# Rows of batch 0 copied from SBUF to SBUF, without a trip through DRAM, and the recurrence's loads moved from the start to groups 4 to 6

## The chip, the cores and the metric

One Trainium2 chip, all 8 cores, one program on each. The time is device microseconds of the slowest core. The cores don't exchange data; each gets its own window of the tokens and writes its own part of the output.

## The reference, cut to what matters

Attention with a second-order Taylor feature map, then a gated recurrence, four time- and channel-mixing layers and a feed-forward layer. Only the first stage is touched here:

```
x: [4, 1024, 128]          # batches, tokens, channels
q = (x @ Wq.T) -> [b, 16 heads, t, 16]
k = (x @ Wk.T) -> [b, 16 heads, t, 16]
v = (x @ Wv.T) -> [b, 16 heads, t, 8]
phi(z) = [1, z / 16**0.25, z*z / (4 * sqrt(2)), z_i * z_j / 4 for i < j]
y = causal sum over s <= t of (phi(q_t) . phi(k_s)) v_s
y = y / causal sum over s <= t of (phi(q_t) . phi(k_s))
x = layernorm(x + y @ Wo.T)
```

The kernel uses that phi(q) . phi(k) is 0.5 * ((1 + q.k / 4)^2 + 1): the scores are squared on ScalarE and 1 is added with the causal mask on VectorE.

## The kernel before, in words

**Projections.** Each batch has four parts, numbered 4b to 4b + 3: q and k of heads 0 to 7, q and k of heads 8 to 15. A part is 128 rows (8 heads x 16 features) x 1024 tokens. PE projects it into a PSUM slot (`project`, line 375), ACT rounds it to `att_hi` (`high`, line 496), DVE takes the rest as `att_lo` (`low`, line 532, counted by the semaphore `split`). `PROJECTIONS` is the order of the start: parts 0 and 1, values 0 and 1, parts 2 and 3, values 2 and 3, `before`; each uses one of four PSUM tiles in turn. `values` are copied to `num` by ACT (line 506).

**Stages.** `hi` and `lo` have two buffers each (`STAGES`); part n uses buffer n % 2. `parts_to_dram(n)` (line 329) stores both to the DRAM tensor `parts`; `high(n)` waits until part n - 2 is stored.

**Rows.** The matmul of the scores wants q and k stacked: per pair of heads a row of ones and three blocks of 16 feature rows, [hi, hi, lo] for q and [lo, hi, hi] for k. `rows(g)` (lines 345 and 346) loads them from `parts`, 12 DMAs of 128 KB per group, each 16 partitions x 2 heads x 4 KB. There are two row buffers, for even and odd groups.

**Groups.** The attention runs over 16 groups g = 4b + gi of four heads. A group has 20 blocks of scores (`score`, PE, line 419, a slot of three in turn), each squared by ACT into a ring of `probs` (`square`, line 511), masked by DVE where it crosses the diagonal (`mask`, line 619), and summed with the values by PE (`add_step`, line 449). DVE takes the sums of a group out in two halves early in the next group (`sums_out`, line 593), and `move_sums` (line 165) moves them by 8 DMAs of 32 KB from `y_strips` to `num` and `den`, SBUF to SBUF, on SP; it waits for both halves. After block 9 of groups 0 to 11 a part of the next batch is projected, split and stored; its `high` stands in ACT's order between two squares. From the second batch on, blocks of group 4b + 3 are followed by the attention's output projection and a transpose of the batch before.

**SP's queue.** Everything on SP is in order. Before the loop: inputs, stores of parts 0 and 1, `rows(0)`, `rows(1)`, stores of parts 2 and 3, 14 loads for the recurrence (line 66), two batches of x (line 73). In group g of the loop: a wait for all scores of group g - 1, `rows(g + 1)`, `move_sums(g - 1)`, any load of x, the store of part 4(b + 1) + gi. The first values projection waits on `v_in` for four loads (`wv`, `wv_strips`, `causal`, `count`).

The orders on PE, ACT and DVE are written out by hand; no planner sets them.

Of the kernel before, what the change touches and what calls it, by code (L numbers as in the profile page):

```python
# [10 lines left out]
P = 128  # L11
# [9 lines left out]
HPG = 4  # L21
# [146 lines left out]
def attention(nc, io, keep):  # L168
# [8 lines left out]
    with ExitStack() as ctx:  # L177
# [14 lines left out]
        hi, lo = ([sb(f"{n}{k}", [P, T], F32R) for k in range(STAGES)] for n in ("hi", "lo"))  # L192
# [17 lines left out]
        w_in, v_in = sem("w_in"), sem("v_in")  # L210
# [32 lines left out]
        ROW_DMAS, Y_DMAS = 12, 2 * HPG  # L243
# [68 lines left out]

        @block.sync
        def _(sp):
# [7 lines left out]
            sp.dma_start(wv_strips[:, :, :], io["wv_strips"]).then_inc(v_in, LOADED)  # L322
            sp.dma_start(causal[:, :], io["causal"]).then_inc(v_in, LOADED)
            sp.dma_start(count[:, :], io["count"]).then_inc(v_in, LOADED)
# [6 lines left out]
            def rows(g):  # L331

                b, gi = divmod(g, GROUPS)
                if g < 2:
                    sp.wait_ge(ones_set, 2 * (g + 1))
                PAIR = HPG // 2 * FEAT
                for k, (stacked, twice, once) in enumerate(((q_rows, (0, 1), 2), (k_rows, (1, 2), 0))):
                    n = N_PARTS * b + 2 * (gi // 2) + k
                    sp.wait_ge(parts_out[n % STAGES], 2 * LOADED * (n // STAGES + 1))
# [8 lines left out]
            for n in (0, 1):  # L348
                parts_to_dram(n)
            rows(0)  # L350
            rows(1)
            for n in (2, 3):
                parts_to_dram(n)
            load_recurrence_constants(sp, io, rec)
            for b in range(X_HELD):
                load_x(sp, io, rec, b)
            for g in range(N_GROUPS):
                b, gi = divmod(g, GROUPS)
                if g >= 1:
                    sp.wait_ge(scores_ready, N_BLOCKS * g)  # L360
                    if g + 1 < N_GROUPS:
                        rows(g + 1)
                    move_sums(keep, sp, g - 1, range(HPG), y_moved[(g - 1) % 2])
                if gi == 1 and b >= X_HELD:
                    load_x(sp, io, rec, b)
                if b + 1 < NB:
# [3 lines left out]
        def _(pe):  # L370
# [9 lines left out]
            for use, (kind, n) in enumerate(PROJECTIONS):  # L380
# [8 lines left out]
                elif kind == "values":  # L389

                    if n == 0:
                        pe.wait_ge(v_in, 4 * LOADED)
# [5 lines left out]
                else:  # L398

                    pe.wait_ge(x_scanned, 2 * NB)  # L400
                    for gi in range(GROUPS):
# [6 lines left out]
            def score(g, m):  # L408
# [5 lines left out]
                if m == 0:  # L414
                    pe.wait_ge(rows_in[gi % 2], ROW_DMAS * LOADED * (g // 2 + 1))
# [76 lines left out]
        def _(act):  # L492
            def high(n, source):
                if n >= STAGES:
                    act.wait_ge(parts_out[n % STAGES], 2 * LOADED * (n // STAGES))
                nc.scalar.mul(hi[n % STAGES][:, :], source[:, :], 1.0 if n % 2 else SCALE).then_inc(hi_done, 1)  # L496

            for use, (kind, n) in enumerate(PROJECTIONS):
# [4 lines left out]
                if kind == "parts":  # L503
                    high(n, out)
                else:
# [1496 lines left out]
```

## Time and profile before

| | |
|---|---|
| median of 3 runs | 599.67 us (599.28 to 639.54) |
| the profiled execution: time | 599.56 us |
| its span (slowest core, 3) | 597.7 us |
| spans of the other cores | 583.2 to 596.6 us |
| PE / ACT / DVE / POOL busy, core 3 | 522.1 / 449.1 / 391.4 / 138.4 us |
| row loads from `parts` | 192 DMAs of 128 KB |
| stores to `parts` | 32 DMAs of 512 KB |
| moves of `y_strips` | 128 DMAs of 32 KB |

The span is from the first to the last instruction on one core, and the time is taken around the whole execution. SPq and ACTq are the instructions by which SP and ACT issue DMAs; their duration is that of the issue, not of the transfer. A timeline row merges neighbours of one kind (x6) and ends with the idle time before it and what ended that.

### The profile page before, as it was taken

What the parts mean: (1) busy time and instruction counts of PE and PEld (TensorE: products, weight loads), DVE (VectorE), ACT (ScalarE), POOL (GpSimd) and SP (SyncE); (2) the same over time, 40 slices, a digit from 0 to 9 for tenths busy, and PEclk for the clock granted to TensorE, in tenths of its full rate; (3) what the DMA queues carried; (4) which work ended last, traced back from release to release, by engine and by line L of the source; (5) the groups of instructions that cost most, each with busy time, mean ns of one, the idle gap of its engine ahead of it and who ended that gap; (6) DMA issues with size and microseconds to landing.
All of it is one profiled execution on the core that took longest, in us unless ns stands there. A gap on an engine that the chain in (4) does not pass through costs nothing. (4 is left out here: it accounts for less than half of the span.)

```text
span 597.7 us, 10526 instructions; the slowest of 8 cores (583.2 to 597.7 us)
## 1 busy us (share of the span) xinstructions
PE 522.1 (87%) x3496; PEld 281.0 (47%) x3496; DVE 391.4 (65%) x985; ACT 449.1 (75%) x743; POOL 138.4 (23%) x175
## 2 busy tenths in 40 slices
PE   2956999999999999999999999974799899895865
PEld 1622333333343333343334334442678788774654
DVE  1511444455768546775466659975799999988466
ACT  1444999999989999989999932452589888884545
POOL 8000000000001000010000101923566566555234
PEclk9957999999999999999999989985799999997679
DMA  7899987758776788778771146000000000000000
GB/s 181 213 138 235 197 177 158 150 125 184 167 161 135 127 174 188 166 98 179 115 156 26 20 99 196 2 0 1 1 1 2 1 2 2 2 2 0 0 2 18
DMA packets 22263, 56.75 MB, mean 95 GB/s; under 512 B 6209, under 2 KB 8642, under 8 KB 21954
## 3 DMA queue, kind: packets, MB, share of 16 engines
q1 hardware_dynamic: 22178, 56.03, 45.5%
q8 instruction: 28, 0.46, 0.4%
q14 instruction: 25, 0.20, 0.2%
q10 hardware_dynamic: 32, 0.07, 0.1%
HBM read 34.84 MB, written 17.04 MB: 87 GB/s over the span
## 5 line engine op out<-in xcount | busy, mean ns | idle before, releaser
L511 ACT ACTIVATE att_probs<-att_slot 128x1024 f32<-128x1024 f32 (+2 forms) x320 | 269.2, 997 | 22.3 <-PE att_slot L419 16.0
L619 DVE SCALAR_TENSOR_TENSOR att_probs<-att_probs,att_causal 128x256 f32<-128x256 f32 x192 | 96.3, 512 | 109.7 <-ACT att_probs L511 108.3
L449 PE MATMUL att_sums<-att_probs,att_v_strips 128*32 128x512 f32 (+3 forms) x1536 | 158.8, 502 | 0.9 <-issue 0.6
L419 PE MATMUL att_slot<-att_q_rows,att_k_rows 49*128 49x512 f32 (+3 forms) x768 | 130.7, 409 | 15.3 <-DMA att_k_rows<-parts 7.9
L419 PEld LDWEIGHTS att_slot<-att_q_rows,att_k_rows 49*128 49x128 f32 x768 | 63.6, 189 | 140.4 <-ACT att_probs L511 108.4
L120 POOL TENSOR_TENSOR rec_rstd<-rec_var_eps,rec_neg_half 128x8 f32<-128x8 f32 (+1 forms) x6 | 9.9, 1644 | 362.5 <-DVE rec_var_eps L113 362.5
L449 PEld LDWEIGHTS att_sums<-att_probs,att_v_strips 128*32 128x32 f32 x1536 | 33.8, 108 | 50.5 <-issue 42.3
L496 ACT ACTIVATE att_hi<-att_slot 128x1024 fp32r<-128x1024 f32 x16 | 16.4, 1025 | 26.3 <-PE att_slot L375 17.3
L1285 PE MATMUL mix_ring<-mix_c_xk,mix_from_ck 128*128 128x256 f32 x112 | 29.7, 411 | 6.6 <-DVE mix_c_xk L1594 6.6
L532 DVE SCALAR_TENSOR_TENSOR att_lo<-att_slot,att_hi 128x1024 fp32r<-128x1024 f32 x16 | 19.6, 1225 | 19.7 <-ACT att_hi L496 19.7
L593 DVE TENSOR_TENSOR y_strips<-att_sums,att_before 128x512 f32<-128x512 f32 x32 | 22.0, 686 | 11.2 <-PE att_sums L449 11.2
L1302 PE MATMUL mix_ring<-mix_from_cv,mix_relu 128*128 128x128 f32 x224 | 27.5, 276 | 1.8 <-ACT mix_relu L1445 1.4
L1302 PEld LDWEIGHTS mix_ring<-mix_from_cv,mix_relu 128*128 128x128 f32 x224 | 27.0, 192 | 3.4 <-ACT mix_relu L1445 2.8
L375 PE MATMUL att_slot<-den,att_wq 128*128 128x512 f32 x32 | 18.4, 702 | 10.6 <-DMA att_wk<-in_wkT 10.5
L1285 PEld LDWEIGHTS mix_ring<-mix_c_xk,mix_from_ck 128*128 128x128 f32 x112 | 21.2, 199 | 11.9 <-DVE mix_c_xk L1594 9.4
L1441 ACT ACTIVATE mix_relu<-mix_ring 128x256 f32<-128x256 f32 x56 | 19.8, 378 | 4.2 <-PE mix_ring L1285 4.1
L611 DVE RECIPROCAL att_weight<-den 128x128 f32<-128x128 f32 x24 | 22.7, 945 | 0.0
L1445 ACT ACTIVATE mix_relu<-mix_relu 128x256 f32<-128x256 f32 x56 | 21.8, 419 | 0.4
L1560 DVE TENSOR_SCALAR mix_cm_xn<-stream,mix_cm_moments,mix_cm_rstd 128x128 f32<-128x128 f32 x30 | 18.5, 655 | 1.9 <-POOL mix_cm_rstd L1830 1.1
L871 ACT ACTIVATE rec_gate_forget<-rec_gate_ps_forget,rec_gate_bias 128x512 f32<-128x512 f32 x6 | 4.1, 688 | 20.4 <-PE rec_gate_ps_forget L807 20.4
L1842 POOL TENSOR_TENSOR mix_e_old<-mix_top 128x256 f32<-128x256 f32 x16 | 11.1, 694 | 35.2 <-DVE mix_top L1616 35.2
L1248 PE MATMUL mix_ring<-mix_from_identity,mix_tm_xn 128*128 128x128 f32 x32 | 6.5, 286 | 13.4 <-DVE mix_tm_xn L1560 13.4
(238 smaller groups left out, 861.3 us busy)
## 6 DMA issues: line engine op xcount, KB each, us to landing
att_q_rows<-parts SPq DMA_DIRECT2D x96, 128.0 KB, 4.1
att_k_rows<-parts SPq DMA_DIRECT2D x96, 128.0 KB, 6.7
parts<-att_hi SPq DMA_DIRECT2D x16, 512.0 KB, 3.3
parts<-att_lo SPq DMA_DIRECT2D x16, 512.0 KB, 4.0
den<-in_xT SPq DMA_DIRECT2D x4, 512.0 KB, 9.9
rec_x_in_tok<-in_x SPq DMA_DIRECT2D x4, 512.0 KB, 5.9
num<-y_strips SPq DMA_DIRECT2D x63, 32.0 KB
den<-y_strips SPq DMA_DIRECT2D x63, 32.0 KB
```

Source lines behind the costliest of these rows:

```text
L419: mm = nc.tensor.matmul(slot[:, to:to + queries.stop - queries.start], k_rows[gi % 2][rows, h, keys], q_rows[gi % 2][rows, h, queries], st ...
L449: mm = nc.tensor.matmul(sums[STRIP * h:STRIP * h + STRIP, from_:to], v_strips[:, j, HPG * gi + h, :], probs[i % RING][:, h, from_ - lo_:to ...
L511: nc.scalar.activation(probs_of(m), scores_of(g, m), ACT.Square).then_inc(squared, 1)
L532: nc.vector.scalar_tensor_tensor(lo[n % STAGES][:, :], source[:, :], 1.0 if n % 2 else SCALE, hi[n % STAGES][:, :].bitcast(F32), ALU.mult, ...
L593: nc.vector.tensor_tensor(y_strips[:, gi % 2, halves[a]].rearrange("p (n t) -> p n t", t=P), sums[:, halves[a]].rearrange("p (n t) -> p n ...
L611: nc.vector.reciprocal(weight[:, :], tile_n(den)).then_inc(weight_done, 1)
L619: nc.vector.scalar_tensor_tensor(diag, diag, 1.0, causal[:, None, :].to_broadcast([P, n_heads_of(m), P]), ALU.add, ALU.mult).then_inc(prob ...
L1285: nc.tensor.matmul(bank_of(r, "c_keys", f), w_ck[:, of_layer(r, FFN, f)], of(c_xk, r), start=True, stop=True).then_inc(kk_ready[f], 1)
L1302: mm = nc.tensor.matmul(bank_of(r, "c_values")[:, cols(t)], of(relu[f], r)[:, cols(t)], w_cv[:, of_layer(r, FC * C, f)], start=(f == 0), s ...
L1441: nc.scalar.activation(of(relu[f], r), bank_of(r, "c_keys", f), ACT.Relu).then_inc(relu_done[f], 1)
L1445: nc.scalar.activation(of(relu[f], r), of(relu[f], r), ACT.Square).then_inc(squared[f], 1)
L1560: ins = nc.vector.tensor_scalar(norm["xn"][r % HELD][:, t, :], token_tile(buf, r, t), norm["moments"][r % HELD][:, t, 0:1], norm["rstd"][r ...
```

## The change

- `hi` and `lo` get four buffers; parts 0 to 3 each have their own, and later parts use buffers 0 and 1.
- Parts 0 to 3 are not stored to DRAM. `first_rows(engine, g, k, h)` copies the rows of one of two heads per pair, for q (k = 0) or k (k = 1), from `hi` and `lo` to the row buffers: 6 DMAs of 64 KB, 16 partitions x 4 KB each. A group of batch 0 takes 24 of them instead of 12 DMAs of 128 KB.
- Group 0's are issued by SP (18) and, for `first_rows(act, 0, 1, 0)`, by ACT (6) behind `high(1)`, ahead of the copies of values. Those of groups 1 to 3 are issued by SP where `rows` stood.
- `high(4)` and `high(5)` wait until the rows of groups 0 and 1 have landed, in place of the stores of parts 2 and 3. `high(2)` and `high(3)` no longer wait.
- The recurrence's constants are loaded in group 4 behind its rows and moves, and x of batches 0 and 1 in groups 5 and 6.
- `wv_strips`, `causal` and `count` get a semaphore `strips_in`, so that the first values projection waits for `wv` alone.

```diff
@@ -189,7 +189,9 @@
         count = sb("count", [P, NT])
 
         STAGES = 2
-        hi, lo = ([sb(f"{n}{k}", [P, T], F32R) for k in range(STAGES)] for n in ("hi", "lo"))
+        FIRST_PARTS = 2 * UNITS
+        hi, lo = ([sb(f"{n}{k}", [P, T], F32R) for k in range(FIRST_PARTS)] for n in ("hi", "lo"))
+        stage = lambda n: n if n < FIRST_PARTS else n % STAGES
 
         ROWS = 1 + 3 * FEAT
         TILE_ROWS = P // 2
@@ -207,7 +209,7 @@
         tiles = slots + [sums]
         halves = [slice(n * BANK, (n + 1) * BANK) for n in range(HALVES)]
 
-        w_in, v_in = sem("w_in"), sem("v_in")
+        w_in, v_in, strips_in = sem("w_in"), sem("v_in"), sem("strips_in")
         x_in = [sem(f"x{b}_in") for b in range(NB)]
         const, strips_ready = sem("const"), sem("strips_ready")
         projected, hi_done, split, values_out = sem("projected"), sem("hi_done"), sem("split"), sem("values_out")
@@ -240,7 +242,9 @@
         steps_to = lambda g, i, a: IN_HALF[a] * g + sum(a in halves_of(n) for n in range(i + 1))
         last_block = lambda i, a: max(m for m, (step, half, _) in enumerate(BLOCKS) if (step, half) == (i, a))
 
-        ROW_DMAS, Y_DMAS = 12, 2 * HPG
+        FIRST_ROW_DMAS, ROW_DMAS, Y_DMAS = 24, 12, 2 * HPG
+        rows_to = lambda g: LOADED * sum(FIRST_ROW_DMAS if n < GROUPS else ROW_DMAS for n in range(g % 2, g + 1, 2))
+        PAIR = HPG // 2 * FEAT
 
         keep["sums_read"], keep["last_moved"] = sums_read, last_moved
         keep["sums_moved"] = ((y_moved[0], Y_DMAS * N_GROUPS // 2 * LOADED), (y_moved[1], Y_DMAS * (N_GROUPS // 2 - 1) * LOADED),
@@ -310,6 +314,20 @@
 
         block = ctx.enter_context(nc.Block())
 
+        def first_rows(engine, g, k, h):
+
+            stacked, twice, once = ((q_rows, (0, 1), 2), (k_rows, (1, 2), 0))[k]
+            n = 2 * (g // 2) + k
+            engine.wait_ge(ones_set, min(4, 2 * (g + 1)))
+            engine.wait_ge(split, n + 1)
+            for pair in range(2):
+                start = HPG * FEAT * (g % 2) + PAIR * pair + FEAT * h
+                low, high = (buf[n][start:start + FEAT, :].bitcast(F32) for buf in (lo, hi))
+                rows_of = lambda blk: slice(pair * TILE_ROWS + 1 + FEAT * blk, pair * TILE_ROWS + 1 + FEAT * (blk + 1))
+                for blk in twice:
+                    engine.dma_start(stacked[g % 2][rows_of(blk), h, :].bitcast(F32), high).then_inc(rows_in[g % 2], LOADED)
+                engine.dma_start(stacked[g % 2][rows_of(once), h, :].bitcast(F32), low).then_inc(rows_in[g % 2], LOADED)
+
         @block.sync
         def _(sp):
             sp.dma_start(keep["real"][:, :], io["real"]).then_inc(keep["real_in"], LOADED)
@@ -319,9 +337,9 @@
             sp.dma_start(wv[:, :], io["wvT"]).then_inc(v_in, LOADED)
             for b in range(1, NB):
                 sp.dma_start(x_T[:, b * T:(b + 1) * T], io["xT"][:, b * T:(b + 1) * T]).then_inc(x_in[b], LOADED)
-            sp.dma_start(wv_strips[:, :, :], io["wv_strips"]).then_inc(v_in, LOADED)
-            sp.dma_start(causal[:, :], io["causal"]).then_inc(v_in, LOADED)
-            sp.dma_start(count[:, :], io["count"]).then_inc(v_in, LOADED)
+            sp.dma_start(wv_strips[:, :, :], io["wv_strips"]).then_inc(strips_in, LOADED)
+            sp.dma_start(causal[:, :], io["causal"]).then_inc(strips_in, LOADED)
+            sp.dma_start(count[:, :], io["count"]).then_inc(strips_in, LOADED)
 
             def parts_to_dram(n):
                 sp.wait_ge(split, n + 1)
@@ -331,12 +349,14 @@
             def rows(g):
 
                 b, gi = divmod(g, GROUPS)
-                if g < 2:
-                    sp.wait_ge(ones_set, 2 * (g + 1))
-                PAIR = HPG // 2 * FEAT
+                if g < GROUPS:
+                    for h in range(2):
+                        for k in range(2):
+                            first_rows(sp, g, k, h)
+                    return
                 for k, (stacked, twice, once) in enumerate(((q_rows, (0, 1), 2), (k_rows, (1, 2), 0))):
                     n = N_PARTS * b + 2 * (gi // 2) + k
-                    sp.wait_ge(parts_out[n % STAGES], 2 * LOADED * (n // STAGES + 1))
+                    sp.wait_ge(parts_out[n % STAGES], 2 * LOADED * ((n - FIRST_PARTS) // STAGES + 1))
                     for pair in range(2):
                         here = slice(HPG * FEAT * (gi % 2) + PAIR * pair, HPG * FEAT * (gi % 2) + PAIR * (pair + 1))
                         low, high = (parts[n, part, here].rearrange("(h f) t -> f h t", f=FEAT) for part in (1, 0))
@@ -345,15 +365,10 @@
                             sp.dma_start(stacked[gi % 2][rows_of(blk), :, :].bitcast(F32), high).then_inc(rows_in[gi % 2], LOADED)
                         sp.dma_start(stacked[gi % 2][rows_of(once), :, :].bitcast(F32), low).then_inc(rows_in[gi % 2], LOADED)
 
-            for n in (0, 1):
-                parts_to_dram(n)
-            rows(0)
+            first_rows(sp, 0, 0, 0)
+            first_rows(sp, 0, 0, 1)
+            first_rows(sp, 0, 1, 1)
             rows(1)
-            for n in (2, 3):
-                parts_to_dram(n)
-            load_recurrence_constants(sp, io, rec)
-            for b in range(X_HELD):
-                load_x(sp, io, rec, b)
             for g in range(N_GROUPS):
                 b, gi = divmod(g, GROUPS)
                 if g >= 1:
@@ -361,8 +376,12 @@
                     if g + 1 < N_GROUPS:
                         rows(g + 1)
                     move_sums(keep, sp, g - 1, range(HPG), y_moved[(g - 1) % 2])
+                if g == 4:
+                    load_recurrence_constants(sp, io, rec)
                 if gi == 1 and b >= X_HELD:
                     load_x(sp, io, rec, b)
+                elif g in (5, 6):
+                    load_x(sp, io, rec, g - 5)
                 if b + 1 < NB:
                     parts_to_dram(N_PARTS * (b + 1) + gi)
 
@@ -389,7 +408,7 @@
                 elif kind == "values":
 
                     if n == 0:
-                        pe.wait_ge(v_in, 4 * LOADED)
+                        pe.wait_ge(v_in, LOADED)
                     else:
                         pe.wait_ge(x_in[n], LOADED)
                     for t in range(NT):
@@ -398,6 +417,7 @@
                 else:
 
                     pe.wait_ge(x_scanned, 2 * NB)
+                    pe.wait_ge(strips_in, 3 * LOADED)
                     for gi in range(GROUPS):
                         mm = nc.tensor.matmul(out[:, gi * NB * NT:(gi + 1) * NB * NT], wv_strips[:, gi, :], x_before[:, :],
                                               start=True, stop=True)
@@ -412,7 +432,7 @@
                 slot = slot_of("block", N_BLOCKS * g + m)
                 slot_free(pe, "block", N_BLOCKS * g + m)
                 if m == 0:
-                    pe.wait_ge(rows_in[gi % 2], ROW_DMAS * LOADED * (g // 2 + 1))
+                    pe.wait_ge(rows_in[gi % 2], rows_to(g))
                 for one_of, h in enumerate((0, 1) if heads == ALL else (heads.start,)):
                     for n, rows in enumerate(row_tiles):
                         to = n * BANK + one_of * (BANK // 2)
@@ -491,9 +511,12 @@
         @block.scalar
         def _(act):
             def high(n, source):
-                if n >= STAGES:
-                    act.wait_ge(parts_out[n % STAGES], 2 * LOADED * (n // STAGES))
-                nc.scalar.mul(hi[n % STAGES][:, :], source[:, :], 1.0 if n % 2 else SCALE).then_inc(hi_done, 1)
+                if n >= FIRST_PARTS + STAGES:
+                    act.wait_ge(parts_out[n % STAGES], 2 * LOADED * ((n - FIRST_PARTS) // STAGES))
+                elif n >= FIRST_PARTS:
+                    for g in range(2):
+                        act.wait_ge(rows_in[g], rows_to(g))
+                nc.scalar.mul(hi[stage(n)][:, :], source[:, :], 1.0 if n % 2 else SCALE).then_inc(hi_done, 1)
 
             for use, (kind, n) in enumerate(PROJECTIONS):
                 out = tiles[use % len(tiles)]
@@ -502,6 +525,8 @@
                 act.wait_ge(projected, use + 1)
                 if kind == "parts":
                     high(n, out)
+                    if n == 1:
+                        first_rows(act, 0, 1, 0)
                 else:
                     nc.scalar.copy(flat(batch_tiles(num, n)), out[:, :]).then_inc(values_out, 1)
 
@@ -529,7 +554,7 @@
 
             def low(n, source):
                 dve.wait_ge(hi_done, n + 1)
-                nc.vector.scalar_tensor_tensor(lo[n % STAGES][:, :], source[:, :], 1.0 if n % 2 else SCALE, hi[n % STAGES][:, :].bitcast(F32),
+                nc.vector.scalar_tensor_tensor(lo[stage(n)][:, :], source[:, :], 1.0 if n % 2 else SCALE, hi[stage(n)][:, :].bitcast(F32),
                                                ALU.mult, ALU.subtract).then_inc(split, 1)
 
             def scan_inputs(b):
@@ -553,7 +578,7 @@
                     if n + 2 < NB:
                         scan_inputs(n + 2)
                 else:
-                    dve.wait_ge(v_in, 4 * LOADED)
+                    dve.wait_ge(strips_in, 3 * LOADED)
                     dve.wait_ge(projected, use + 1)
                     for gi in range(GROUPS):
                         ins = nc.vector.tensor_tensor(before[:, gi, :].rearrange("p (b n) -> p b n", n=NT),
```

## Rows read from the trace of the kernel before

**Rows 1.** Spans and mean granted clock of single cores.

```profile
core 3: 597.7 us, clock 0.936
...
core 5: 583.2 us, clock 0.959
```

**Rows 2.** Line 593 on core 3, then core 5: count, ns min/median/max, first and last start.

```profile
L593 DVE TENSOR_TENSOR y_strips<-att_sums,att_before x32: 682/684/692, 65.1 to 345.8; 128x512 f32<-128x512 f32 x32
...
L593 DVE TENSOR_TENSOR y_strips<-att_sums,att_before x32: 682/684/692, 54.4 to 335.0; 128x512 f32<-128x512 f32 x32
```

**Rows 3.** Waits of core 3 up to 70 us: total us, times, longest.

```profile
PE att_slot L419 <- DMA att_k_rows<-parts: 7.9, 1, 7.9
ACT att_hi L496 <- DMA parts<-att_lo: 6.4, 1, 6.4
```

**Rows 4.** Timeline of core 3, all engines: start, us, instruction, idle before.

```profile
28.50 0.48 DVE L559 TENSOR_TENSOR att_before<-att_slot,att_count 128x32 f32<-128x32 f32 x4 [0.34 <-PE att_slot L402]
...
36.34 1.65 PE L419 MATMUL att_slot<-att_q_rows,att_k_rows 49*128 49x512 f32 x6 [7.95 <-DMA att_k_rows<-parts]
...
37.17 6.58 ACT L511 ACTIVATE att_probs<-att_slot 128x1024 f32<-128x1024 f32 x8 [8.45 <-PE att_slot L419]
...
53.30 1.02 ACT L496 ACTIVATE att_hi<-att_slot 128x1024 fp32r<-128x1024 f32 x1 [6.45 <-DMA parts<-att_lo]
...
65.15 0.69 DVE L593 TENSOR_TENSOR y_strips<-att_sums,att_before 128x512 f32<-128x512 f32 x1 [0.69 <-PE att_sums L449]
```

**Rows 5.** Timeline of core 5 (three rows), then of core 4.

```profile
32.06 1.65 PE L419 MATMUL att_slot<-att_q_rows,att_k_rows 49*128 49x512 f32 x6 [5.27 <-DMA att_k_rows<-parts]
...
44.14 1.02 ACT L496 ACTIVATE att_hi<-att_slot 128x1024 fp32r<-128x1024 f32 x1 [1.57 <-PE att_slot L375]
...
54.39 0.69 DVE L593 TENSOR_TENSOR y_strips<-att_sums,att_before 128x512 f32<-128x512 f32 x1 [0.74 <-PE att_sums L449]
...
48.98 1.02 ACT L496 ACTIVATE att_hi<-att_slot 128x1024 fp32r<-128x1024 f32 x1 [5.25 <-DMA parts<-att_lo]
...
63.01 0.69 DVE L593 TENSOR_TENSOR y_strips<-att_sums,att_before 128x512 f32<-128x512 f32 x1 [1.87 <-PE att_sums L449]
```

**Rows 6.** Stretches of core 3: engines busy, then PE's granted clock, DMA share, GB/s.

```profile
55.60:58.00 2.40, 2.36 (x12) 0.70 (x12) 0.58 (x1) 2.08 (x3) 0.00 (x0) 0.50 0.89 130
...
28.50:34.00 5.50, 0.00 (x0) 0.00 (x0) 1.39 (x8) 0.22 (x1) 0.00 (x0) 0.62 1.05 138
...
346.80:351.00 4.20, 4.20 (x11) 2.35 (x12) 1.54 (x3) 1.93 (x2) 0.00 (x0) 0.59 0.25 49
```

**Rows 7.** SP's issues at the start, core 3.

```profile
16.59 0.33 SPq L329 DMA_DIRECT2D parts<-att_hi  x1
...
19.35 0.32 SPq L329 DMA_DIRECT2D parts<-att_hi  x1
...
39.49 9.08 SPq L66 DMA_DIRECT2D rec_state<-in_in_c  x1
```

**Rows 8.** SP's issues in groups 1 to 3, core 3.

```profile
62.68 0.80 SPq L345 DMA_DIRECT2D att_q_rows<-parts  x2
63.52 0.42 SPq L346 DMA_DIRECT2D att_q_rows<-parts  x1
...
77.74 0.55 SPq L329 DMA_DIRECT2D parts<-att_hi  x1
...
99.77 0.78 SPq L345 DMA_DIRECT2D att_q_rows<-parts  x2
```

**Rows 9.** The moves of sums (line 165), core 3: ns min/median/max, first and last.

```profile
L165 SPq DMA_DIRECT2D den<-y_strips x63: 624/625/1757, 72.4 to 350.3; - x63
L165 ACTq DMA_DIRECT2D num<-y_strips x1: 1202/1202/1202, 346.9 to 346.9; - x1
L165 ACTq DMA_DIRECT2D den<-y_strips x1: 637/637/637, 348.1 to 348.1; - x1
```

**Rows 10.** The first reader of the last moves (line 899), core 3.

```profile
L899 DVE RECIPROCAL den<-den x4: 1744/1744/1753, 352.8 to 360.9; 128x256 f32<-128x256 f32 x4
```

## The prediction

> **What bounds the kernel now.** I read the spans of the cores first [rows 1]: the slowest, core 3, runs 597.7 us, core 5 only 583.2. Second come the first and last sums_out (line 593) of the two [rows 2]: 65.1 to 345.8 on core 3, 54.4 to 335.0 on core 5, intervals of 280.7 and 280.6 us. So the attention keeps one pace once group 1 is under way, and the 10.7 us between the two cores arise before the first sums_out. Behind the last one core 3 has 597.7 - 345.8 = 251.9 us, core 5 has 248.2; the change touches nothing there. What counts is therefore what ends before the first sums_out, and any new wait in groups 1 to 6.
>
> Core 3's waits up to 70 us [rows 3] show two on a DMA: the first score on k rows, 7.9 us, and high(4) on the stores of parts, 6.4 us. The timeline [rows 4] places them: first score at 36.34, high(4) at 53.30, first sums_out at 65.15. On core 5 [rows 5] these stand at 32.06, 44.14 and 54.39, and there high(4) waits for no DMA.
>
> From high(4) to the first sums_out core 5 takes 54.39 - 44.14 = 10.25 us, core 3 takes 65.15 - 53.30 = 11.85 and core 4 63.01 - 48.98 = 14.03 [rows 4, 5]. Behind its pause core 3's PE had a granted clock of 0.50, the lower level (1.2 GHz) [rows 6]. A wait there costs its length and 1.6 to 3.8 us more.
>
> **Part 1: the store and reload of batch 0 go.** The first row copy needs only the split of part 0 and can go where the first store went, at 16.59 [rows 7]. Eight stores leave SP. In return a group's rows are 24 DMAs of 16 partitions x 4 KB (65.5 KB) instead of 12 of twice that; the bytes are equal.
>
> The decisive term is p, the time from one of these issues on SP to the next. The trace has no copy of this form. Row loads from DRAM give the low end: 0.42 us and 0.045 between [rows 8], 0.465. The y_strips moves are SBUF to SBUF too, over 8 partitions: at least 0.624 in all 126 on SP [rows 9], 0.667 with the pause between. I take 0.667, the row nearest in kind. The high end: if the 0.20 above a DRAM load comes once per 8 partitions, 0.865. Landing: the last move was issued at 350.3 and its reader began at 352.8 [rows 9, 10], so 2.5 us.
>
> The transfer should keep pace with 0.667: row loads alone in the queue moved 138 GB/s at a full DMA share [rows 6], 0.475 us for 65.5 KB, and the moves' 49 GB/s took a quarter of the DMA share [rows 6].
>
> Rows(0): SP issues 18 copies, ACT the other 6. SP's last is issued at 16.59 + 17 x 0.667 = 27.9 and lands at 30.4. ACT's six start at the second split, 19.3 (the second store went at 19.35 [rows 7]); ACT's only moves took 1.20 and 0.64 us [rows 9], so 1.20 + 5 x 0.667 = 4.5 us, to 23.9. Queued behind them on ACT are the two copies of values, high(2), high(3) and two more copies, each about 1.0, as high(4)'s 1.02 [rows 4]. PE waits for the first copy at 24.9, then runs values(2), values(3) and before to about 29.8; before_done follows at 30.4, against 28.50 + 0.48 = 28.98 now [rows 4]. So ACT's issues delay the projections by 1.4 us, hidden while rows(0) lands no earlier than 30.4. The first score comes at 30.5 instead of 36.34.
>
> Splitting v_in lets PE go a little earlier into values(0), which the later waits hide. The four stages cost only SBUF.
>
> **Part 2: high(4) gets another releaser.** It overwrites stage 0, so it waits for all of rows(0) and rows(1), 42 copies on SP. The last starts at 16.59 + 41 x 0.667 = 43.9 and lands at 46.4. Without that wait ACT would be ready at 41.0: first score 30.5, 0.8 to the first square, and 46.85 - 37.17 = 9.7 to the end of the tenth (53.30 less its 6.45 of idle [rows 4]). So ACT still waits 5.4 us, with PE's slots and DVE's low(4) behind it, and the clock is lost as now; but high(4) is at 46.4 instead of 53.3, **6.9 us earlier**. First sums_out 58.2.
>
> **Part 3: SP in groups 1 and 2.** Two groups last 99.77 - 62.68 = 37.1 us, by the row loads that open them [rows 8]. In group 1 SP now issues rows(2), 24 x 0.667 = 16.0, then moves(0), 8 x 0.667 = 5.3, then the stores of parts(5), twice 0.55 and the pauses, 1.2 [rows 8]: 22.5 us, where a group gives it 18.55. Rows(3) starts 22.5 after group 1's start, its last copy at 22.55 + 23 x 0.667 = 37.9, landed at 40.4; group 3's first score needs it at 37.1. That is **a new wait of 3.3 us**, with ACT and DVE behind PE, and 1.6 of clock as on core 3 above: +4.9. Moves(0) and moves(1) are needed two groups later and parts(5) by high(7): no wait. From group 4 on the rows are DRAM loads again, 12 x 0.465 = 5.6 us, and SP catches up in group 3.
>
> **Part 4: the recurrence's loads move.** rec_state's issue took 9.08 us behind a full queue [rows 7]. These loads now come in group 4 behind rows(5) and moves(3), which end about 14 us into it: 14 x 0.465 = 6.5 us, to 21, and then the stores of parts(8). If the 9 us come along, 30 and 31, rows(6) is issued by 37 and lands near 40, where 37.1 is due: 0 to +3. I take 0, since no backlog of 24 row loads and four stores stands before it there. w_in and x(0) are first used in group 7. A gain beyond part 2 from their leaving the start is excluded: high(4)'s releaser no longer queues with them.
>
> **Sum.** -6.9 + 3.3 + 1.6 + 0 = -2.0 us. The profiled execution took 599.56 with its span of 597.7, and the median of three runs is 599.67, so the trace stands for them: 599.56 - 2.0 = **597.6**. As a function of p the same terms are 41p - 34.2 (high(4)) and 47p - 26.45 (group 3), together 88p - 60.65: zero at p = 0.689, just above my value.
>
> **The rivals.** *A, the forecast*, p from 0.64 to 0.70: -4.3 to +1.0, and up to 2.2 more for each pause if the clock behaves as on core 4. Its own range is 594 to 603; chance 0.45.
>
> *B, quick issue, slower transfer*: SP needs 0.465, but three copies in a row read the same 16 partitions, and lack the overlap of row loads. Midway between 0.475 and 0.667, 0.57 us each: high(4) at 19.1 + 41 x 0.57 = 42.5, 10.8 earlier, and rows(3) lands before 37.1, since SP starts it in time: 588.8. For it: an issue costs 0.42 or 0.33 whatever the size [rows 7, 8]; against it stand the 126 moves. The Trainium skill, page "SBUF — State Buffer", section "Door 1: The DMA port swizzle", holds that DMA bandwidth depends on the SBUF ports reached, and measured 104 GB/s for 16 adjacent partitions; by it a copy takes an estimated 0.63 us and B would end at 591.2. The 138 GB/s of the row loads lies above that figure. Chance 0.20.
>
> *C, dear issue, the slow side*: a copy over 16 partitions costs SP more than one over 8. It decides at PE's first score of group 3, from p = 0.689 on; from 0.834 high(4) is late as well. At 0.865 it is +15.5, 615.1. For it: the price rose with SBUF on both sides, and nothing shows it independent of partitions; against it: row loads over 16 partitions and stores over 128 cost alike. Chance 0.20, a little over half of it beyond +12.
>
> *D, all hidden*: p = 0.465 with the transfers keeping pace. Rows(1) has landed at 38.2, before ACT asks, and group 3 is on time. From first score to sums_out core 5 took 22.3 us: 30.5 + 22.3 = 52.8, -12.3, 587.2. Chance 0.10.
>
> *E*: A, and group 4 late by the 3 us of part 4: up to 602. Chance 0.05.
>
> **The numbers.** 597.6, range 588 to 611, from between B and D to the middle of C. A measurement of this kernel tells about 2% from no change, so the bounds are 587.7 and 611.7. Faster 0.07 (D, mostly), slower 0.13 (C beyond the bound and mishaps), the same 0.80.
>
> **What the changed profile would show.** Right: issues of rows from att_hi and att_lo 0.62 us each; first score near 30.5; high(4) near 46.4, released by a DMA of rows; first sums_out near 58; 285.5 us from the first to the last of them, the 4.9 in front of group 3's first score. Wrong: issues of 0.43 (B, D) or above 0.7 (C); high(4) without a wait; a wait in group 1 or 2, or behind the recurrence's loads in groups 5 to 7. It fails most easily in p, where 0.1 us is worth 8.8.

## The result, and the profile after

Before the median was 598.74 us (596.58 to 646.90, 15 runs), after it 600.82 us (598.22 to 625.37, 15 runs). The ratio is 1.0039, with a 95% interval of 1.0025 to 1.0053: the change costs 2.1 to 2.3 us, where 2.0 less had been forecast. Ratios and intervals here, and in the experiments, leave out the executions in which one die was disturbed.

The profiled execution took 600.24 us. The spans of four cores, with the granted clock; the rows of before are [rows 1]:

```profile
core 0: 598.4 us, clock 0.944
...
core 3: 593.6 us, clock 0.953
core 4: 597.5 us, clock 0.936
core 5: 591.2 us, clock 0.955
```

Core 0 is now the slowest and core 3 a middling one. The first and last sums_out (line 618 in the changed kernel, 593 in the one before) of core 0, then of core 4, against [rows 2]:

```profile
L618 DVE TENSOR_TENSOR y_strips<-att_sums,att_before x32: 682/683/692, 59.3 to 347.4; 128x512 f32<-128x512 f32 x32
...
L618 DVE TENSOR_TENSOR y_strips<-att_sums,att_before x32: 681/683/693, 60.7 to 345.6; 128x512 f32<-128x512 f32 x32
```

The interval is 288.1 us on core 0 and 284.9 on core 4; over the eight cores it is 284.7 to 288.1, median 285.5, where it had been 280.5 to 280.7. Behind the last sums_out core 0 has 598.4 - 347.4 = 251.0 us, within the 248 to 252 of before. So the time was won ahead of the first sums_out and lost again behind it. The waits of core 0 up to 70 us (total us, times, longest), against [rows 3]:

```profile
ACT num L531 <- issue: 7.4, 1, 7.4
...
ACT att_hi L519 <- DMA att_k_rows<-att_lo: 5.8, 1, 5.8
...
PE att_slot L439 <- DMA att_k_rows<-att_lo: 3.6, 1, 3.6
...
PE att_slot L415 <- ACT num L531: 2.5, 1, 2.5
```

The kinds are the old ones with a new releaser: k rows 3.6 us where it was 7.9, high(4) 5.8 where it was 6.4. (The old figures are core 3's.) New are ACT's 7.4 us ahead of its first copy of values, of which its six DMA issues take 5.6, and PE's 2.5 behind that copy. The timeline of core 0 places the points, against [rows 4]; the last row is group 3's first score:

```profile
29.61 1.22 PE L439 MATMUL att_slot<-att_q_rows,att_k_rows 49*128 49x512 f32 x6 [3.59 <-DMA att_k_rows<-att_lo]
...
45.66 1.02 ACT L519 ACTIVATE att_hi<-att_slot 128x1024 fp32r<-128x1024 f32 x1 [5.84 <-DMA att_k_rows<-att_lo]
...
59.34 0.69 DVE L618 TENSOR_TENSOR y_strips<-att_sums,att_before 128x512 f32<-128x512 f32 x1 [1.52 <-PE att_sums L469]
...
98.37 0.80 PE L439 MATMUL att_slot<-att_q_rows,att_k_rows 49*128 49x512 f32 x2 [3.63 <-DMA att_k_rows<-att_lo]
```

That last wait, 3.63 us, is the new one of part 3. It stands between 3.1 and 3.9 us on seven cores and at 1.9 on core 4. SP's issues on the same core, against [rows 7, 8]; ACT's first issues, against [rows 9], are the last three rows:

```profile
13.51 1.22 SPq L328 DMA_DIRECT2D att_q_rows<-att_hi  x2
14.78 0.59 SPq L329 DMA_DIRECT2D att_q_rows<-att_lo  x1
...
18.52 2.57 SPq L328 DMA_DIRECT2D att_q_rows<-att_hi  x2
...
43.12 0.59 SPq L329 DMA_DIRECT2D att_k_rows<-att_lo  x1
...
56.27 1.16 SPq L328 DMA_DIRECT2D att_q_rows<-att_hi  x2
...
72.79 0.71 SPq L165 DMA_DIRECT2D num<-y_strips  x1
...
79.28 2.24 SPq L328 DMA_DIRECT2D att_q_rows<-att_hi  x2
...
95.80 0.59 SPq L329 DMA_DIRECT2D att_k_rows<-att_lo  x1
...
14.64 1.25 ACTq L328 DMA_DIRECT2D att_k_rows<-att_hi  x2
15.93 0.61 ACTq L329 DMA_DIRECT2D att_k_rows<-att_lo  x1
16.57 2.34 ACTq L328 DMA_DIRECT2D att_k_rows<-att_hi  x2
```

The 42 issues of rows(0) and rows(1) run from 13.51 to 43.12 + 0.59 = 43.71, rows(2) begins at 56.27, the moves behind it at 72.79, rows(3) at 79.28, 23.0 us after rows(2), and ends at 95.80 + 0.59 = 96.39. Single issues take 0.59, but some take much longer, such as 2.57 for two on SP and 2.34 for two on ACT. Per copy that makes 0.719 us at the start, 0.685 in group 1 and 0.713 in group 2; over the cores 0.661 to 0.719, 0.662 to 0.702 and 0.680 to 0.716.

Last, PE's granted clock behind the pause of high(4), core 0 and then core 3 of the changed kernel (columns as in [rows 6]):

```profile
54.00:56.00 2.00, 2.00 (x14) 0.83 (x6) 0.00 (x0) 1.29 (x2) 0.00 (x0) 0.50 0.00 0
...
54.00:56.00 2.00, 2.00 (x20) 0.80 (x22) 0.56 (x1) 1.76 (x2) 0.00 (x0) 1.00 0.00 0
```

In the same 2 us one core is at the lower level and the other at the upper. From high(4) to the first sums_out core 0 takes 59.34 - 45.66 = 13.7 us, core 3 11.7. Over all eight cores this stretch goes with the time that PE spent at the lower level in it: about 3 us on core 5 (11.2 us in all), 7 on cores 1, 2, 3 and 7 (11.7 to 12.5), 10 on cores 0, 4 and 6 (13.6 to 14.0).

### The profile page after: what moved, and what is told of

The parts are those of the page before. It is cut to its first block and busy times, and to the rows that moved or that the text cites. A ratio compares the mean times of both kernels' runs of the same rounds, so it can differ in the third digit from the quotient of the medians.

```text
span 598.4 us, 10576 instructions; the slowest of 8 cores (591.2 to 598.4 us)
## 1 busy us (share of the span) xinstructions
PE 520.4 (87%) x3496; PEld 278.5 (47%) x3496; DVE 390.3 (65%) x985; ACT 448.9 (75%) x743; POOL 138.6 (23%) x175
## 5 line engine op out<-in xcount | busy, mean ns | idle before, releaser
L469 PE MATMUL att_sums<-att_probs,att_v_strips 128*32 128x512 f32 (+3 forms) x1536 | 162.5, 512 | 0.9 <-issue 0.6
L439 PE MATMUL att_slot<-att_q_rows,att_k_rows 49*128 49x512 f32 (+3 forms) x768 | 132.1, 414 | 13.9 <-DMA att_k_rows<-att_lo 7.2
L469 PEld LDWEIGHTS att_sums<-att_probs,att_v_strips 128*32 128x32 f32 x1536 | 34.2, 110 | 52.6 <-issue 44.2
L1310 PEld LDWEIGHTS mix_ring<-mix_c_xk,mix_from_ck 128*128 128x128 f32 x112 | 21.1, 199 | 12.7 <-DVE mix_c_xk L1619 10.2
L1867 POOL TENSOR_TENSOR mix_e_old<-mix_top 128x256 f32<-128x256 f32 x16 | 11.1, 696 | 35.4 <-DVE mix_top L1641 35.4
```

The source lines that it names most:

```text
L439: mm = nc.tensor.matmul(slot[:, to:to + queries.stop - queries.start], k_rows[gi % 2][rows, h, keys], q_rows[gi % 2][rows, h, queries], st ...
L469: mm = nc.tensor.matmul(sums[STRIP * h:STRIP * h + STRIP, from_:to], v_strips[:, j, HPG * gi + h, :], probs[i % RING][:, h, from_ - lo_:to ...
L1310: nc.tensor.matmul(bank_of(r, "c_keys", f), w_ck[:, of_layer(r, FFN, f)], of(c_xk, r), start=True, stop=True).then_inc(kk_ready[f], 1)
```

## The experiments

"After" in the edits is the changed kernel; lines left out are marked by three dots, among them the counts and semaphores that follow from an edit. Each comparison is with runs of the kernel before on the same chip.

**Two groups copied.** Groups 2 and 3 load their rows from DRAM again.

```diff
+        COPIED = 2
...
-                if g < GROUPS:
+                if g < COPIED:
                     for h in range(2):
                         for k in range(2):
                             first_rows(sp, g, k, h)
                     return
...
             rows(1)
+            for n in (2, 3):
+                parts_to_dram(n)
```

> The changed kernel, but only groups 0 and 1 get their rows by SBUF copies; parts 2 and 3 are stored behind rows(1) and rows(2) and rows(3) are the old loads from DRAM. Theory 1 (24 issues of about 0.65 us per group on SP make group 3's rows late, and the clock falls in that pause): the wait in front of group 3's first score is gone, first to last sums_out is 280.6 us again, the first sums_out stays near 58, and the time is 4 to 7 us below the changed kernel, about 594.5. Theory 2 (the copies as such disturb later groups): an interval above 283 stays. Theory 3 (the start gains nothing on the slowest core): the interval is 280.6 but the time is that of the kernel before, 598.7.

Median 595.16 us, ratio 0.9933 (0.9913 to 0.9954). The wait in front of group 3 is gone on every core; the interval is back at 280.4 to 281.8 on all eight (core 0 first, then core 4):

```profile
L623 DVE TENSOR_TENSOR y_strips<-att_sums,att_before x32: 682/684/693, 62.4 to 343.1; 128x512 f32<-128x512 f32 x32
...
L623 DVE TENSOR_TENSOR y_strips<-att_sums,att_before x32: 682/685/692, 57.2 to 337.9; 128x512 f32<-128x512 f32 x32
```

Theory 1 holds. Measured against the same kind of reference, after is 1.0039 / 0.9933 = 1.0107 of this kernel: group 3's lateness costs about 6.4 us (4.9 to 7.9 by the two intervals), and the start gains 0.67%, 4.0 us (2.8 to 5.2). The last of the eight first sums_out stands at 62.4 here, on core 0, which reached high(4) 1.1 us later than core 7 and took 15.0 us from there against its 13.8.

**Sixteen copies.** In groups 2 and 3 one copy of the doubled high block is left out, so those scores lack it.

```diff
-                for blk in twice:
+                for blk in (twice if g < 2 else twice[:1]):
...
```

> The changed kernel with 16 instead of 24 copies for each of groups 2 and 3 (the second high block is left out, so those scores lack it). Theory 1 (SP's issue time): SP needs 16 x 0.65 + 5.3 + 1 = 17 us in group 1, less than the 18.6 of a group, so no wait stands in front of group 3, the interval is 280.6 and the time 4 to 7 us below the changed kernel. Theory 2 (transfer time of the copies): a third less data helps as well, so this run alone does not tell them apart; read it beside the run with half the bytes.

Median 594.81 us, ratio 0.9929 (0.9908 to 0.9950); interval 280.4 to 281.7. SP's issues on core 0, rows(2), moves(0), rows(3):

```profile
53.70 0.52 SPq L328 DMA_DIRECT2D att_q_rows<-att_hi  x1
54.27 0.59 SPq L329 DMA_DIRECT2D att_q_rows<-att_lo  x1
...
65.01 0.71 SPq L165 DMA_DIRECT2D num<-y_strips  x1
...
72.90 0.55 SPq L328 DMA_DIRECT2D att_q_rows<-att_hi  x1
...
82.38 0.59 SPq L329 DMA_DIRECT2D att_k_rows<-att_lo  x1
```

Rows(3) begins 72.90 - 53.70 = 19.2 us after rows(2), not 23.0, and its last copy is issued 28.7 us after that start, not 39.5: nothing waits.

**Half the bytes in groups 2 and 3.** All 24 copies, with 512 of 1024 tokens each; the rest of those rows keeps its old content.

```diff
+                here = slice(0, T if g < 2 else T // 2)
-                low, high = (buf[n][start:start + FEAT, :].bitcast(F32) for buf in (lo, hi))
+                low, high = (buf[n][start:start + FEAT, here].bitcast(F32) for buf in (lo, hi))
...
```

> The changed kernel with all 24 copies for groups 2 and 3, each with 512 of 1024 tokens (2 KB per partition; the rest of the rows is left as it was). Theory 1 (SP's issue time): issues stay at 0.59 to 0.62 us, the wait in front of group 3's first score stays at 3 to 4 us, less at most the 0.3 us that the last copy's transfer is shorter and the sporadic longer issues, and the time is that of the changed kernel within 1.5 us. Theory 2 (transfer time, ports of the 16 partitions): with half the bytes the wait is gone and the time is 4 to 7 us lower.

Median 601.64 us, ratio 1.0048 (1.0018 to 1.0078), which is after's. Rows(3) on SP, core 0, and then group 3's first score on PE:

```profile
80.33 2.25 SPq L329 DMA_DIRECT2D att_q_rows<-att_hi  x2
82.63 0.59 SPq L330 DMA_DIRECT2D att_q_rows<-att_lo  x1
83.26 1.22 SPq L329 DMA_DIRECT2D att_q_rows<-att_hi  x2
...
96.02 0.59 SPq L330 DMA_DIRECT2D att_k_rows<-att_lo  x1
...
98.12 0.53 PE L440 MATMUL att_slot<-att_q_rows,att_k_rows 49*128 49x512 f32 x2 [3.25 <-DMA att_k_rows<-att_lo]
```

The issues take what they took with twice the bytes, the long one of 2.25 for two included, and the wait is 3.25 us (3.0 to 4.3 over the cores). With the run before, this settles group 3: the number of issues on SP decides, not the bytes.

**Half the bytes in groups 0 and 1.** The same for the first two groups; a memset over all partitions, of the same length, sets the other half to ones.

```diff
+                here = slice(0, T // 2 if g < 2 else T)
-                low, high = (buf[n][start:start + FEAT, :].bitcast(F32) for buf in (lo, hi))
+                low, high = (buf[n][start:start + FEAT, here].bitcast(F32) for buf in (lo, hi))
...
-                nc.gpsimd.memset(buf[0:TILE_ROWS + 1, :, :].bitcast(F32), 1.0).then_inc(ones_set, 1)
+                nc.gpsimd.memset(buf[:, :, :].bitcast(F32), 1.0).then_inc(ones_set, 1)
```

> The changed kernel with half the tokens in the copies of groups 0 and 1 (the other half of those rows holds ones from a wider memset) and whole copies in groups 2 and 3. Theory 1 (SP's issue time sets the first score and high(4), and the longer issues at the start come from ACT issuing beside SP): SP's 42 issues again take 0.66 to 0.72 us each, high(4) comes at most 1 us earlier, the time is that of the changed kernel within 1.5 us. Theory 2 (the longer issues at the start are a full queue, so transfers set the pace there): 0.63 to 0.65 us each, high(4) 2 to 4 us earlier and the time 2 to 4 lower.

Median 598.38 us, ratio 0.9984 (0.9968 to 1.0000), 0.55% or 3.3 us below after's. SP's first issues on core 0:

```profile
14.30 1.22 SPq L329 DMA_DIRECT2D att_q_rows<-att_hi  x2
15.56 0.59 SPq L330 DMA_DIRECT2D att_q_rows<-att_lo  x1
16.20 1.23 SPq L329 DMA_DIRECT2D att_q_rows<-att_hi  x2
...
20.05 1.23 SPq L329 DMA_DIRECT2D att_q_rows<-att_hi  x2
```

The long issues at 15 to 21 us are gone on this core though ACT issues beside SP as before (one of 2.31 us for two stays, at 27.65), and ACT's own six take 3.8 us instead of 5.6. Over the cores the 42 issues take 0.634 to 0.667 us each, and high(4)'s median is 44.1 instead of 45.4. The transfers point to the reason. This is the stretch from 18 to 21 us on core 0 of the changed kernel, and then of this one (the last two columns are DMA share and GB/s):

```profile
18.00:21.00 3.00, 0.82 (x2) 0.00 (x0) 0.00 (x0) 0.70 (x1) 0.00 (x0) 1.00 0.98 101
...
18.00:21.00 3.00, 3.00 (x8) 1.10 (x6) 1.07 (x2) 0.60 (x1) 0.00 (x0) 1.00 0.46 102
```

Two queues that each issue a copy of 65.5 KB every 0.64 us ask for an estimated 205 GB/s; 101 were moved, at a DMA share of 0.98. With half the bytes they ask for 102, and 102 were moved at 0.46. So at the start theory 2 holds: the transfers set the pace while both queues issue. In size it holds in part: high(4) came 1.3 us earlier and not 2 to 4 (2.1 when counted from SP's first copy, whose start scatters by 2 to 4 us between the cores), and where the rest of the 3.3 us was won is not shown.

**All of group 0 on SP.** ACT's six copies go back to SP.

```diff
             first_rows(sp, 0, 0, 1)
+            first_rows(sp, 0, 1, 0)
             first_rows(sp, 0, 1, 1)
...
-                    if n == 1:
-                        first_rows(act, 0, 1, 0)
```

> The changed kernel with ACT's six copies issued by SP. Theory 1 (one interval p for all): six more issues on SP put the last copy of rows(0) and of rows(1) 6 x 0.65 = 3.9 us later, the first score near 33 and high(4) near 49.5, and the time 3 to 5 us above the changed kernel, about 604.5. Theory 2 (SP and ACT delay each other's issues while both issue, and the sporadic longer issues on SP come from that): the copies on SP keep 0.64 apart, the first score is at most 2 us later and the time within 2 us of the changed kernel.

Median 603.72 us, ratio 1.0072 (1.0043 to 1.0102). SP on core 1, the first and the last of rows(0) and rows(1), and its first score:

```profile
14.22 1.20 SPq L328 DMA_DIRECT2D att_q_rows<-att_hi  x2
...
44.07 0.58 SPq L329 DMA_DIRECT2D att_k_rows<-att_lo  x1
...
31.01 1.65 PE L440 MATMUL att_slot<-att_q_rows,att_k_rows 49*128 49x512 f32 x6 [5.72 <-DMA att_k_rows<-att_lo]
```

48 full copies take 14.22 to 44.65, 0.634 each, with no long issue up to 30 us; from 18 to 21 us the eight cores moved 100 to 109 GB/s at a DMA share of 0.62 to 0.68. Over the cores SP's part takes 30.6 us at the median, in the changed kernel 28.8: ACT's six issues save SP not 6 x 0.64 = 3.8 us but 1.8. The whole got 0.33%, 2 to 3 us, slower, at the edge of what the two intervals can tell: a result between the two theories.

**The recurrence's loads back at the start.**

```diff
             rows(1)
+            load_recurrence_constants(sp, io, rec)
+            for b in range(X_HELD):
+                load_x(sp, io, rec, b)
...
-                if g == 4:
-                    load_recurrence_constants(sp, io, rec)
...
```

> The changed kernel with the recurrence's loads back at the start, behind rows(1). Theory 1 (they are off every path in either place, since high(4) now waits for copies issued before them): same time within 1.5 us, high(4) and the wait of group 3 unchanged. Theory 2 (their move is a gain of its own): 2 us or more slower, with high(4) or the store of part 4 late.

Median 600.78 us, ratio 1.0024 (1.0006 to 1.0042), against after's 1.0039 (1.0025 to 1.0053): no difference that can be told. SP on core 1:

```profile
47.56 0.43 SPq L66 DMA_DIRECT2D rec_state<-in_in_c  x1
...
57.14 1.15 SPq L328 DMA_DIRECT2D att_q_rows<-att_hi  x2
```

rec_state's issue takes 0.43 us where it took 9.08 [rows 7], now that the 24 row loads and four stores no longer stand ahead of it. Group 1's rows(2) begins at 57.14 and waits for nothing of this.

**The loads moved, nothing else**, in the kernel before.

```diff
-            load_recurrence_constants(sp, io, rec)
-            for b in range(X_HELD):
-                load_x(sp, io, rec, b)
...
+                if g == 4:
+                    load_recurrence_constants(sp, io, rec)
...
```

> The kernel before, with the recurrence's loads moved to groups 4 to 6 and nothing else. Theory 1 (the stores of parts 2 and 3, for which high(4) waits, are late behind two groups of row loads and not because of the recurrence's loads): high(4) stays near 50, the time within 2 us of before. Theory 2 (their many small packets hold back the stores that were issued just before them): high(4) falls to 42 to 46, as on the one core of before that had no wait, the first sums_out to 54 to 57, and the time is 5 to 7 us lower, about 593: then the cheap half of the change holds the gain.

Ratio 0.9992 (0.9970 to 1.0014), theory 1. High(4) has a median of 48.4 over the cores, so these loads had held the stores up by a microsecond or so at most. Core 2:

```profile
51.72 1.02 ACT L497 ACTIVATE att_hi<-att_slot 128x1024 fp32r<-128x1024 f32 x1 [4.67 <-DMA parts<-att_lo]
```

**The kernel before once more**, for a second profile.

> The kernel before once more, for a second profile of all eight cores. Theory 1 (the 6.9 us of part 2 failed since one core's high(4), the latest of eight at 53.3, was taken for all): the median of high(4) over the cores is again 49 to 50.5 and its latest 51 to 54, on another core than 3. Theory 2 (core 3 is always the late one): core 3 is again latest by over 1 us.

Time 599.33 us. High(4) on cores 3, 5 and 7:

```profile
51.94 1.02 ACT L496 ACTIVATE att_hi<-att_slot 128x1024 fp32r<-128x1024 f32 x1 [6.71 <-DMA parts<-att_lo]
...
52.21 1.02 ACT L496 ACTIVATE att_hi<-att_slot 128x1024 fp32r<-128x1024 f32 x1 [6.79 <-DMA parts<-att_lo]
...
43.35 1.02 ACT L496 ACTIVATE att_hi<-att_slot 128x1024 fp32r<-128x1024 f32 x1 [2.61 <-DMA parts<-att_lo]
```

The median is 49.3, the latest 52.21, on core 5, and the first sums_out stands between 53.1 (core 7) and 65.7 (core 3). Both profiles of before agree: the first sums_out spreads over 11 to 13 us between the cores, and the slowest core is the one where it comes last. Theory 1 holds by core 5. That core 3 is second, 0.3 us behind, and has the last first sums_out again is chance: in 53 executions of the kernel before, core 3 alone was the slowest in 3.

**A fifth stage.** The version with two groups copied, and buffers of its own for part 4.

```diff
-        hi, lo = ([sb(f"{n}{k}", [P, T], F32R) for k in range(FIRST_PARTS)] for n in ("hi", "lo"))
+        hi, lo = ([sb(f"{n}{k}", [P, T], F32R) for k in range(FIRST_PARTS + 1)] for n in ("hi", "lo"))
-        stage = lambda n: n if n < FIRST_PARTS else n % STAGES
+        stage = lambda n: n if n < FIRST_PARTS else 0 if n % 2 else FIRST_PARTS
...
-                elif n >= FIRST_PARTS:
+                elif n == FIRST_PARTS + 1:
                     for g in range(2):
                         act.wait_ge(rows_in[g], rows_to(g))
```

> The version with groups 0 and 1 copied and groups 2 and 3 from DRAM (595.2 us), with a fifth pair of stage buffers for part 4, so that high(4) waits for no DMA. Theory 1 (what is left at the start is high(4)'s wait of 5 to 6 us plus PE's clock lost in it, and the slowest core is the one that loses most of the clock, 14 to 15 us from high(4) to the first sums_out against 10.3 without a pause): high(4) at 41, the first sums_out at 51 to 53 on all cores instead of 54.8 to 62.4, and the time 6 to 9 us lower, about 587.5. Theory 2 (the pause of high(4) costs only its length, the rest of the spread is from elsewhere): 3 to 5 us lower.

Median 588.03 us, ratio 0.9811 (0.9786 to 0.9836). Core 1's high(4), then its first sums_out:

```profile
42.57 1.02 ACT L524 ACTIVATE att_hi<-att_slot 128x1024 fp32r<-128x1024 f32 x1 [0.66 <-PE att_slot L399]
...
52.82 0.69 DVE L623 TENSOR_TENSOR y_strips<-att_sums,att_before 128x512 f32<-128x512 f32 x1 [0.75 <-PE att_sums L474]
```

High(4) waits for PE only, at 40.5 to 44.2, and from there to the first sums_out every core takes 10.2 or 10.3 us. In "two groups copied" that took 11.6 to 15.0. The ratio fell by another 1.2%, 7 us, for one wait of 5 to 6 us: theory 1.

**One group copied.** Rows(0) by copies; all four parts are stored, and rows(1) to rows(3) load from DRAM. High(4) waits for rows(0) and part 0's store alone.

```diff
+            for n in (0, 1):
+                parts_to_dram(n)
             rows(1)
+            for n in (2, 3):
+                parts_to_dram(n)
...
                 elif n >= FIRST_PARTS:
-                    for g in range(2):
-                        act.wait_ge(rows_in[g], rows_to(g))
+                    act.wait_ge(rows_in[0], rows_to(0))
+                    act.wait_ge(parts_out[n % STAGES], 2 * LOADED)
```

> Only group 0's rows are copied; all four parts of batch 0 are stored behind those copies and groups 1 to 3 load from DRAM; four stages, so high(4) waits for the copies of group 0 and the store of part 0 alone. Theory 1: high(4) has no DMA wait here either, since both have landed by about 34, first sums_out at 51 to 53, no wait in front of groups 1 to 3, time about 587.5, like the five-stage version. Theory 2 (the stores and the loads of rows(1) collide at the start and group 1's first score waits): rows(1) lands after 52 and part of the gain is lost, 590 to 595.

Median 588.01 us, ratio 0.9814 (0.9792 to 0.9837): theory 1, the same as with five stages, with 24 copies instead of 48. First score and high(4) on core 4:

```profile
31.20 1.65 PE L442 MATMUL att_slot<-att_q_rows,att_k_rows 49*128 49x512 f32 x6 [2.47 <-DMA att_k_rows<-att_lo]
...
43.91 1.02 ACT L522 ACTIVATE att_hi<-att_slot 128x1024 fp32r<-128x1024 f32 x1 [2.19 <-PE att_slot L397]
```

**Four stages, no copies.** The kernel before with the loads moved and its own buffers for parts 0 to 3.

> No copies at all: the kernel before with the recurrence's loads moved and four stages, so that high(4) waits for part 0's store instead of part 2's. Theory 1 (of the 10.9 us that the one-group version gains, the missing pause of high(4) is the larger part and the earlier first score about 4 to 5): first score near 34.5, high(4) without a DMA wait near 46, first sums_out near 56.5, time near 592.5. Theory 2 (the copies carry the gain): 597 or more.

Median 591.23 us, ratio 0.9867 (0.9839 to 0.9895). Core 0's first score and high(4):

```profile
34.58 1.65 PE L424 MATMUL att_slot<-att_q_rows,att_k_rows 49*128 49x512 f32 x6 [7.27 <-DMA att_k_rows<-parts]
...
46.35 1.02 ACT L503 ACTIVATE att_hi<-att_slot 128x1024 fp32r<-128x1024 f32 x1 [1.26 <-PE att_slot L380]
```

The first score is no earlier than before (median over the cores 34.3, against 34.0 and 33.5 in the two profiles of before), and high(4) waits for PE alone. So of the 1.9% that the version with one copied group gains, 1.3% are the two more stages and about 0.5% the copies: theory 1.

## Why the prediction was wrong

The path was read rightly: the start gained, and group 3 became late. Two terms of the sum were mis-sized, and both the same way; the first clearly, the second at the edge of what the intervals tell.

**The bound and the fixed pace** held: every kernel without a new wait has 280.4 to 282.5 us from first to last sums_out and, on nearly all cores, 248 to 252 behind it.

**The issue interval p.** An issue of 0.62, taken from the moves, was 0.59; the landing of 2.5 us is what the page after gives for SP's copies (2.4 to 2.6, while ACT's took 4.1 to 4.3). But 0.667 did not count the long issues between. Measured, p was 0.66 to 0.72, on both sides of 0.689, where the sum in p changes its sign. Put in, 0.70 gives 88 x 0.70 - 60.65 = +1.0.

**Part 1, the first score.** Forecast 30.5; 28.2 to 30.7. ACT's issues took 5.6 us (14.64 to 20.25) instead of 4.5; on seven cores the projections behind them ended no later than the rows landed, on core 5 PE waited for them last.

**Part 2, the 6.9 us of the start: this step failed.** For the core on which it was worked out it came true: high(4) forecast at 46.4, measured at 46.56 on core 3, where p was 0.661. But 53.30 had been the latest high(4) of eight, and the time is that of the slowest core. The latest went from 53.30 (52.21 in the second profile) to 46.67, on core 4: 5.5 to 6.6 us earlier, where the prediction's 41p - 34.2 gives 6.0 at the median p of 0.688. The rest was lost behind it. The step took "the clock is lost as now", 11.85 us from high(4) to the first sums_out as on core 3; core 4 needed 14.0. So the latest first sums_out went from 65.1 (65.7) only to 60.7, where 58.2 had been forecast: 4.4 to 5.0 us earlier. Of the time, 4.0 us of gain are left once group 3 is mended. The early cores, with no DMA wait before ([rows 5], core 5), now wait like the rest: the median high(4) went from 49.7 (49.3) to 45.4.

**The clock.** 11.85 us was core 3's figure and stood there at 11.7. Over the eight cores it was 11.2 to 14.0 in the changed kernel, and up to 15.0 in its variants. When all cores wait and reach high(4) within 3 us of each other, as here, the slowest is likely one that pays the high end: cores 0 and 4 were the slowest two, and both had the lower level for about 10 us. The prediction named the 2.2 us more but left them out of its sum.

**Part 3, group 3 late by 3.3 us and 1.6 of clock.** The mechanism is right to the place: rows(3) began 23.0 us after rows(2) (22.5 forecast), and the wait was 1.9 to 3.9. The term was +4.9 and measured 6.4 (4.9 to 7.9), by the version without it. The median core's 285.5 - 280.6 = 4.9 is exactly the forecast; core 0, which set the time, lost 7.5, of which 3.6 are the wait. The other 3.9 go with the clock once more: from 92 to 118 us PE was at the lower level for about 10 us on core 0, 3 to 7 on the others. Also, rows(4) was not quite caught up: group 4's first score waited 0.8 us on core 3 and 1.0 on core 7.

**Part 4 at nothing** was right by two runs. Its rival E did not show: in group 4 rec_state's issue took 0.43 us.

**Sum.** -4.0 + 6.4 = +2.4, against the measured 0.39% (2.3 us); forecast were -6.9 + 4.9 = -2.0. Of the rivals, B and D fell with the first issue of 0.59. C was right in kind, a dearer p decided in group 3, at its cheap end: its price was put on 16 partitions costing more than 8, while the issues cost the same and the long ones between made the difference. At the start those come from transfers. The Trainium skill, page "SBUF — State Buffer", section "Door 1: The DMA port swizzle", by which a copy would take an estimated 0.63 us, agrees with that: SP alone, at 0.634, had no long issue up to 30 us, and two queues together did. In groups 2 and 3, where the bytes didn't matter, what makes single issues long stays open.

## What to carry to other kernels

A queue's issue time is a budget per stage: count every issue of a group against the group's length before trading one DMA for two. Where the slowest of several cores is timed, work a saved wait out on all of them; the core with the longest wait shows the most that can be won, and cores that had none may lose. Price a pause that stays by the dearest clock loss that any core shows, and not by one core's. And look at who frees the buffer before speeding up the data's way: two more stages alone, without any copy, gave 1.3%, with one group copied 1.9%, with all four and high(4) behind two of them the time rose by 0.4%.

## What the runs showed of the hardware

- Issuing a copy within SBUF mostly took 0.59 to 0.62 us, over 16 partitions or 8, with 64 KB or 32 KB; a load or store of DRAM beside it 0.42 to 0.44. Single copies took over 1.5 us now and then.
- ACT and SP issuing copies at the same time slowed each other: ACT's six took 5.6 us, and SP gained 1.8 us instead of 3.8. Full copies moved 101 GB/s on core 0 at a DMA share of 0.98; with half the bytes ACT's six took 3.8 us. The Trainium skill, page "DMA: Bandwidth & Descriptors", section "Issuing engines are not separate DMA queues", holds that several issuing engines save only the sequencer's issue time; here, with the transfers near their limit, they didn't save all of that either.
- The wait of high(4), which left PE idle for 2.3 to 4.5 us in the changed kernel, costs more than its length, and not the same on each core: from high(4) on, 10.2 to 10.3 us without it, 11.2 to 14.0 with it and 11.1 to 15.0 in the variants, the granted clock 0.50 for about 3 to 10 us of the stretch in the changed kernel. On three cores whose high(4) waited only 1.8 to 3.5 us for a store, with PE idle for 0.8 to 1.1 us (two in the second profile of before, one with the loads moved), the clock did not fall, and the stretch took 9.7 to 9.8.
